# A five-layer graph GRU in fp16 pairs: the prologue rewritten, and the first four steps taking their own state's products first

### Which function is being tuned?

```python
h = jnp.maximum(_layernorm(x, axis=-1), 0.0)          # x: (32, 256, 128) fp32
A = (adj != 0).astype(x.dtype)                        # adj: (32, 256, 256)
for l in range(5):
    m = jnp.einsum('bnd,de->bne', h, weight[l])
    agg = jnp.einsum('bij,bid->bjd', A, m)
    gi = agg @ w_ih.T + b_ih
    gh = h @ w_hh.T + b_hh
    r = sigmoid(i_r + h_r); z = sigmoid(i_z + h_z)    # i_*, h_*: thirds of gi, gh
    n = tanh(i_n + r * h_n)
    h = (1.0 - z) * n + z * h
return x + h * nodemask[..., None]
```

### What does the change do?

The four preparing rounds become one straight program per engine. The weight maxima reach all partitions by three matmuls with a broadcast operand, so the scales are worked out on every partition and need no second product. Only layer 0's table V is complete before step 0; the tables of layers 1 to 4 are completed in steps 1 to 4, and the products for layers 3 and 4 stand at the ends of steps 2 and 3. Steps 0 to 3 take the nine products of the own state (for r, hn, z) ahead of the six with the aggregate; the next aggregate follows those six. The Relu and the high part of pairs 2 and 3 stand behind z in steps 0 and 1, and the sum of the first states moves from VectorE to GpSimd. What is not shown regroups the same operations into functions.

```diff
-            def setup(k):
-                if k == -PREP:
...
-                if k == -PREP + 1:
-                    pe.wait_ge(s_dve_own, OWN_MAX)
-                    for i in range(3):
-                        t = nc.tensor.transpose(p_s[0:1, i * 128:(i + 1) * 128], w_max[:, i:i + 1], ident[:, :])
-                    t.then_inc(s_pe_setup, 1)
-                    pe.wait_ge(s_setup_used, 1)
-                    for l in range(2):
-                        nc.tensor.matmul(p_v[l], wlT[:, l, :], ihT[:, :], start=True, stop=True
-                                         ).then_inc(s_pe_setup, 1)
-                    pe.wait_ge(s_ones, 1)
...
-                if k == -PREP + 2:
-                    nc.tensor.matmul(p_v[2], wlT[:, 2, :], ihT[:, :], start=True, stop=True
-                                     ).then_inc(s_pe_setup, 1)
...
+            def layer_weights(l):
+                nc.tensor.matmul(p_v[l], wlT[:, l, :], ihT[:, :], start=True, stop=True).then_inc(s_pe_setup, 1)
...
+            def start():
...
+                pe.wait_ge(s_copied, 1)
+                pe.wait_ge(s_max, 1)
+                for i in range(3):
+                    t = nc.tensor.matmul(p_r[:, i * D:(i + 1) * D], w_max[:, i:i + 1].to_broadcast([128, 128]),
+                                         ident[:, :], start=True, stop=True)
+                t.then_inc(s_pe_setup, 1)
+                pe.wait_ge(s_small_in, 48)
+                nc.tensor.transpose(p_rows, rows[:, :], ident[0:70, 0:70]).then_inc(s_pe_setup, 1)
+                pe.wait_ge(s_copied, 2)
+                layer_weights(0)
+                aggregate(-1)
+                pe.wait_ge(s_copied, 3)
+                layer_weights(1)
+                layer_weights(2)
...
@@ -381,6 +375,7 @@
                     wait(pe, s_a, pair + 1)
                     if k == 0:
                         pe.wait_ge(s_weights, 1)
+                        pe.wait_ge(s_bias, 1)
...
             def step(k):
-                if k < 0:
-                    setup(k)
...
-                if k < 0:
-                    aggregate(k)
-                if k == -1:
-                    pe.wait_ge(s_scales, 1)
-                    nc.tensor.matmul(p_v[3], wlT[:, 3, :], ihT[:, :], start=True, stop=True
-                                     ).then_inc(s_pe_setup, 1)
...
                     V = VT[:, layer, :, :]
-                    if k == 0:
-                        pe.wait_ge(s_weights, 1)
-                    if k == GP:
-                        pe.wait_ge(s_weights, L)
+                    if k < GSTEPS and k % GP == 0:
+                        wait(pe, s_weights, layer + 1)
+                    if k < GP:
+                        wait(pe, s_ht0, 16 * (pair + 1))
+                        wait(pe, s_r, k)
+                        products(p_r, 0, WT, (hi, lo), True, False)
+                        wait(pe, s_t, k)
+                        products(p_hn, 2, WT, (hi, lo), True, True).then_inc(s_phn, 1)
+                        wait(pe, s_z, k)
+                        products(p_z, 1, WT, (hi, lo), True, False)
+                        wait(pe, s_agglo, k + 1)
+                        products(p_r, 0, V, (ahi, alo), False, True).then_inc(s_pr, 1)
+                        products(p_z, 1, V, (ahi, alo), False, True).then_inc(s_pz, 1)
+                        aggregate(k)
+                        wait(pe, s_u, k)
+                        products(p_in, 2, V, (ahi, alo), True, True).then_inc(s_pin, 1)
+                        if k >= 2:
+                            wait(pe, s_weights, k)
+                            layer_weights(k + 1)
+                        return
...
@@ -445,43 +446,71 @@
                     wait(pe, s_z, k)
                     products(p_z, 1, WT, (hi, lo), True, False)
                     products(p_z, 1, V, (ahi, alo), False, True).then_inc(s_pz, 1)
-                    setup(k)
-                    if k == 0:
-                        pe.wait_ge(s_weights, 2)
...
+            start()
             run(pe, step)
...
         @block.scalar
...
-                if k == 2:
-                    hi_part(4, 10)
+            def relu(q, w, c):
+                return nc.scalar.activation(h0[w][:, c, :], xs[:, q, c, :], ACT.Relu,
+                                            bias=shift[w][:, c:c + 1], scale=rstd[w][:, c:c + 1])
+            def first_state(q, w):
+                wait(act, s_shift, q + 1)
+                wait(act, s_h0lo, before(q))
+                for c in range(CH):
+                    t = relu(q, w, c)
+                t.then_inc(s_x0, 1)
+            def first_hi(q, w):
+                wait(act, s_x0, q + 1)
+                nc.scalar.activation(hN[:, q, 0, :, :], h0[w][:, :, :], ACT.Copy).then_inc(s_h0hi, 1)
+            def aggregated_hi(k):
+                if real(k + 1):
+                    a, w = k + 1, (k + 1) % 2
+                    wait(act, s_agg, a + 1)
+                    wait(act, s_pin, a - 1)
+                    nc.scalar.activation(agg[w][:, 0, :], p_agg[w][:, :], ACT.Copy).then_inc(s_agghi, 1)
+            def start():
+                act.dma_start(ih_raw, w_ih.rearrange("(g f) e -> f g e", g=3)).then_inc(s_w_in[0], 16)
+                act.dma_start(hh_raw, w_hh.rearrange("(g f) e -> f g e", g=3)).then_inc(s_w_in[1], 16)
+                act.wait_ge(s_ones, 1)
+                nc.scalar.activation(warm[:, :], one[:, :], ACT.Sigmoid)
+                act.dma_start(rows[0:64, :], mask_v).then_inc(s_small_in, 16)
+                act.dma_start(rows[64:67, :], b_ih.rearrange("(g f) -> g f", g=3)).then_inc(s_small_in, 16)
+                act.dma_start(rows[67:70, :], b_hh.rearrange("(g f) -> g f", g=3)).then_inc(s_small_in, 16)
+                act.wait_ge(s_pe_setup, IH)
+                nc.scalar.activation(ihT[:, :], p_r[:, 0:G3], ACT.Copy).then_inc(s_copied, 1)
+                act.wait_ge(s_pe_setup, WL0)
+                nc.scalar.activation(wlT[:, 0, :], p_in[:, 0:D], ACT.Copy).then_inc(s_copied, 1)
+                first_state(0, 0)
+                first_hi(0, 0)
+                act.wait_ge(s_scales, 1)
+                act.wait_ge(s_pe_setup, HH)
+                nc.scalar.activation(WT[:, 0, :], p_hn[:, 0:G3], ACT.Copy, scale=scales[:, 1:2]).then_inc(s_whi, 1)
+                layer_weights_hi(0)
+                nc.scalar.activation(wlT[:, 1:L, :].rearrange("p l d -> p (l d)"), p_z[:, :], ACT.Copy
+                                     ).then_inc(s_copied, 1)
+                aggregated_hi(-1)
+                first_state(1, 1)
+                first_hi(1, 1)
+                layer_weights_hi(1)
             def candidate(o, i, cols):
...
                 if real(k):
                     if k == 0:
-                        hi_part(2, 7)
-                        hi_part(3, 9)
                         act.wait_ge(s_bias, 1)
...
+                aggregated_hi(k)
...
                     nc.scalar.activation(z[k % 2][:, :], p_z[:, :], ACT.Sigmoid, bias=bias_z[:, :],
                                          scale=scales[:, 2:3]).then_inc(s_z, 1)
-                if k >= 0:
-                    setup(k)
-                first_state(k, 0)
-                first_state(k, 1)
+                if k < GP - 2:
+                    first_state(k + 2, k % 2)
+                    first_hi(k + 2, k % 2)
+                if 1 <= k < GP:
+                    layer_weights_hi(k + 1)
...
+            start()
             run(act, step)
...
+            def weight_scales():
+                dve.wait_ge(s_pe_setup, MAX)
...
+                nc.vector.tensor_scalar(scales[:, 0:1], top[:, 4:5], S_V, None, ALU.mult)
+                nc.vector.tensor_scalar(scales[:, 2:3], top[:, 3:4], 1.0 / (S_V * S_AGG), None, ALU.mult
+                                        ).then_inc(s_scales, 1)
+                dve.wait_ge(s_scales, 1)
+            def layer_weights_lo(l):
...
+            def start():
+                dve.wait_ge(s_x_in[0], 16)
+                statistics(0, 0)
+                moments_of(0, 0)
+                dve.wait_ge(s_w_in[0], 16)
+                nc.vector.tensor_reduce(w_max[:, 0:1], ih_raw, AX.XY, ALU.max, apply_absolute_value=True)
+                dve.wait_ge(s_w_in[2], 16)
+                nc.vector.tensor_reduce(w_max[:, 1:2], w_raw, AX.XY, ALU.max, apply_absolute_value=True)
+                dve.wait_ge(s_w_in[1], 16)
+                nc.vector.tensor_reduce(w_max[:, 2:3], hh_raw, AX.XY, ALU.max, apply_absolute_value=True
+                                        ).then_inc(s_max, 1)
+                dve.wait_ge(s_x_in[1], 16)
+                statistics(1, 1)
+                weight_scales()
+                adjacency_tile(0, 0)
+                moments_of(1, 1)
+                dve.wait_ge(s_whi, 1)
+                nc.vector.scalar_tensor_tensor(WT[:, 1, :], p_hn[:, 0:G3], scales[:, 1:2], WT[:, 0, :],
+                                               ALU.mult, ALU.subtract)
+                layer_weights_lo(0)
+                aggregated_lo(-1)
```

(244 more changed lines are left out.)

114 lines of the change are left out of this document (17 added, 97 removed).

### What does the profiler show before the change?

The page is one execution under the profiler, slowest core; times in us unless marked ns, Lnnn a source line. Parts: engine busy times, 40 slices in busy tenths (PEclk is TensorE's granted clock), DMA queues, the critical chain, the costliest instruction groups (busy, mean ns, idle before and its releaser), DMA issues.

```text
span 409.3 us, 6634 instructions
## 1 busy us (share of the span) xinstructions
PE 392.1 (96%) x2125; PEld 209.7 (51%) x2125; DVE 349.2 (85%) x644; ACT 305.2 (75%) x490; POOL 267.9 (65%) x240
## 2 busy tenths in 40 slices
PE   4779999999999999999999999999999999999993
PEld 3335555555555555555555555555555555555552
DVE  5999988887988888889898898988889778787877
ACT  4766787878877697878787777879786776776762
POOL 2645756566768768676767768777867845455644
PEclk9999999999999999999999999999999999999998
DMA  7753556546444727465753466374633353423253
GB/s 209 203 88 64 130 88 142 82 126 117 90 79 88 171 52 179 64 144 85 169 71 79 101 119 153 85 173 53 155 59 71 81 92 60 80 51 54 51 78 103
DMA packets 125135, 42.35 MB, mean 103 GB/s; under 512 B 99046, under 2 KB 125100, under 8 KB 125100
## 3 DMA queue, kind: packets, MB, share of 16 engines
q1 hardware_dynamic: 123680, 41.24, 49.4%
q10 hardware_dynamic: 1420, 0.69, 0.6%
HBM read 13.34 MB, written 4.19 MB: 43 GB/s over the span
## 4 chain that ended last, share of the span: by engine, by line
PE 69%; POOL 10%; issue 10%; DVE 7%; ACT 2%; DMA 1%; DVEq 0%; POOLq 0%
PE p_agg L390 13%; PE p_z L417 6%; PE p_z L416 6%; PE p_z L415 6%; PE p_r L415 6%; PE p_r L417 6%; PE p_r L416 6%; POOL zh L860 5%; POOL hT L852 4%; PE p_hn L416 3%; PE p_hn L417 3%; PE p_hn L415 3%; PE p_in L417 3%; PE p_in L415 3%; PE p_in L416 3%
## 5 line engine op out<-in xcount | busy, mean ns | idle before, releaser
L852 POOL TENSOR_TENSOR hT<-h,hT 128x512 f16<-128x512 f32 x77 | 89.0, 1156 | 114.0 <-ACT hT L545 114.0
L860 POOL TENSOR_TENSOR zh<-z,h 128x512 f32<-128x512 f32 (+1 forms) x81 | 111.8, 1381 | 3.0 <-ACT z L497 1.9
L390 PE MATMUL p_agg<-A,hN 128*128 128x256 f16 x640 | 82.9, 273 | 0.3 <-POOL hN L820 0.2
L538 ACT ACTIVATE agg<-p_agg 128x512 f16<-128x512 f32 x80 | 47.7, 596 | 38.0 <-PE p_agg L390 37.6
L390 PEld LDWEIGHTS p_agg<-A,hN 128*128 128x128 f16 x640 | 62.5, 98 | 25.0 <-POOL hN L820 0.7
L720 DVE TENSOR_TENSOR ru<-ru,p_in 128x512 f32<-128x512 f32 (+1 forms) x81 | 54.9, 679 | 23.2 <-PE p_in L417 23.1
L551 ACT ACTIVATE z<-p_z,bias_z,scales 128x512 f32<-128x512 f32 x79 | 61.4, 777 | 10.3 <-PE p_z L417 10.2
L532 ACT ACTIVATE ru<-p_r,bias_r,scales 128x512 f32<-128x512 f32 x80 | 60.8, 760 | 0.2 <-PE p_r L417 0.2
L784 DVE SCALAR_TENSOR_TENSOR ru<-p_hn,bias_hn,ru 128x512 f32<-128x512 f32 x80 | 59.3, 742 | 0.5 <-ACT ru L532 0.5
L679 DVE TENSOR_TENSOR agg<-p_agg,agg 128x512 f16<-128x512 f32 x80 | 54.4, 681 | 0.0
L545 ACT ACTIVATE hT<-h 128x512 f16<-128x512 f32 x77 | 48.1, 624 | 4.4 <-DVE h L711 2.0
(11 more groups left out here) (137 smaller groups left out, 772.5 us busy)
## 6 DMA issues: line engine op xcount, KB each, us to landing
adj_in<-in_adj SPq DMA_DIRECT2D x16, 512.0 KB, 4.2
xs<-in_x SPq DMA_DIRECT2D x14, 256.0 KB, 4.5
out<-adj_in SPq DMA_DIRECT2D x14, 256.0 KB, 2.5
hN<-hT SPq DMA_TRANSPOSE x77, 3.0
xs<-in_x SPq DMA_DIRECT2D x1, 512.0 KB, 3.8
h<-in_L_gnn_weight SPq DMA_DIRECT2D x1, 320.0 KB, 5.1
hT<-hN SPq DMA_TRANSPOSE x16, 3.1
out<-adj_in ACTq DMA_DIRECT2D x1, 256.0 KB, 2.4
```

The lines of the kernel that those rows point to most:

```text
L390: t = nc.tensor.matmul(p_agg[w][:, b * N:(b + 1) * N], hN[:, pair, part, 2 * b + hf, :], A[:, pair, 2 * b + hf, :], start=(m == 0), stop=( ...
L852: nc.gpsimd.tensor_tensor(hT[:, pair, 1, :], h[:, pair, :], hT[:, pair, 0, :], ALU.subtract).then_inc(s_lo, 1)
L860: nc.gpsimd.tensor_tensor(zh[k % 2][:, cols], z[k % 2][:, cols], h[:, slot(k), cols], ALU.mult).then_inc(s_zh, 1)
```

### How fast was the old version?

| what | value |
|---|---|
| time, median of 3 | 411.21 us (410.91 to 411.24) |
| the profiled execution | 411.06 us, span 409.3 us |
| TensorE (PE) busy | 392.1 us, 96% of the span |
| VectorE (DVE) busy | 349.2 us, 85% |
| ScalarE (ACT) busy | 305.2 us, 75% |
| GpSimd (POOL) busy | 267.9 us, 65% |
| granted TensorE clock, mean | 0.996 |

### Did it help?

Run time went up by 0.7%.

The changed kernel takes 414.14 us (413.91 to 415.17 over four runs) against 411.20 us: ratio 1.007, 95% interval 1.0054 to 1.0085, 2.94 us slower. The profiled execution is the slowest of the four, 415.17 us with a span of 413.4 us, so its trace holds some 1.0 us more than the typical loss.

What follows compares the result with a forecast made beforehand. TensorE bounds the steady part from 45.70 us. Gains of 0.8 us at the start and about 3.4 us idle, less 0.8 us product and about 2.6 us waits, net 0.8 us: 410.4 us, range 409.0 to 411.8.

Steps and rivals of the forecast that it cites:

- The start: Prologue ahead of step 0: the first state's Relu, ready at 7.60 but begun at 8.43, start earlier; 0.8 us gained.
- The waits for pairs 2 and 3: Early steps: TensorE waits for these pairs' states where it waited for aggregates; about 2.6 us lost, 1.3 us each.
- The new order of products: Steps 0 to 3: nine own products first let step 0 begin before the aggregate completes; part of 3.4 us idle goes.
- The way to end slower that was named: GpSimd: fourth pair's low part queues behind zh; step 3 starts some 1.8 us later, giving 412.3 us; chance of slower 0.14.

### Why was the prediction wrong?

A gain of 0.8 us to 410.4 us was forecast; the kernel became 2.94 us slower (411.20 to 414.14), beyond the upper bound of 411.8 as well.

The main cause is TensorE's slow clock at the start. The rewritten prologue copies the transposed weights of layers 1 to 4 only after the scales, so the products for layers 1 and 2 can no longer fill the time ahead of the first aggregate. TensorE stood idle there for 1.72 us in the profiled execution, where the longest gap at that place had been 0.26 us. It ran at 1.2 GHz ahead of that gap and behind it, through the aggregate, two layer products and the first products of step 0. With six matmuls of no use put into that gap, and nothing else changed, the kernel took 411.88 us: 2.26 of the 2.94 us came back, and in the trace z of step 0 stood at 19.71 instead of 22.70.

- **The start.** The prediction counted 0.8 us gained because the first state's Relu could begin earlier. They did, and its transpose was issued at 11.09 instead of 11.98. But step 0 began 1.70 us later, at 17.05: the layer products for layers 1 and 2, 1.49 us each at half clock, stand ahead of it. This step failed: it followed the state's chain alone, and the sum has no term for TensorE's own work ahead of step 0 or for its clock. The gain of the chain itself was nearly right: with those two products moved behind steps 0 and 1, step 0 waited only for the state and began at 14.68, 0.67 us earlier than before the change. Where the products stood was not what counted most, since the kernel still took 413.29 us then.
- **The waits for pairs 2 and 3.** It was foreseen that TensorE would wait for states where it had waited for aggregates, with 1.3 us put down for each of two pairs. For pair 2 that was right in kind and too small: 1.2 us for its low part and 2.5 us for its transpose, both ahead of step 2. Pair 3 cost no wait of its own for its transpose in that execution. The size was missed in part because z of step 0, behind which pair 2's Relu stand, came late itself: at 22.70 with step 0 at half clock, against 19.71 with the gap filled, where the wait for pair 2's transpose was 1.28 us.
- **The clock after a wait.** The prediction priced a wait at its length. After the wait of 2.5 us ahead of step 2 the window from 31.20 to 36.00 ran at a mean of 0.64 of full clock. Filling this second gap alone gave 413.04 us, 1.10 us back, with single runs from 411.62 to 414.68; filling both gave 411.73, hardly more than the first alone. So the second gap seems to follow mostly from the first.
- **The new order of products.** Put alone into the kernel before, it took 411.20 us, the same as without it. That it can fill waits for aggregates was right (2.4 us of them before, 0.2 after); that this comes out as time was wrong. With the rewritten prologue kept and the old order of products put back, the kernel took 412.51 us, 1.63 us less than with both changes; the order may thus cost something behind the slow start, which no run separates from the clock.
- **The way to end slower that was named**, step 3 held up some 1.8 us by the fourth pair's low part (1.8 on the count of 410.4 makes 412.2, not the 412.3 written), was the right kind on the wrong pair: step 2 waited for the third. It left out the clock.

The late states are the second link: with the preparation of pairs 2 and 3 moved ahead on VectorE, GpSimd and ScalarE, their transposes issued one step earlier, and the rest left as changed, the kernel took 410.45 us, 0.2% faster than before the change. This fits a loss that needs both, a slow step 0 and states that hang behind its z, but does not show it, since its traced execution had full clock at step 0. Nor is a full clock there enough: with that preparation moved ahead on ScalarE and GpSimd alone, pair 2's statistics and shift staying as late as they were, step 0 ran at full clock in the traced execution and the kernel took 413.29 us, because pair 2's Relu, waiting for its shift, held up r of step 0.

What stays open: the rewritten prologue without filling matmuls showed full clock behind its gap in some profiled executions (gaps of 1.41, 1.74 and 1.79 us) and half clock in others (1.72, 1.84, 2.37). What stood ahead of the gap does not decide it either: the layer product there took 1.58 us, at half clock, ahead of 1.41, 1.72, 1.79 and 1.84. In the traced execution with the first gap filled, the clock was already full ahead of the filling matmuls; that they keep it full rests on the ten runs within 0.64 us (411.48 to 412.12), all below the four of the changed kernel (413.91 to 415.17), not on that trace.

### What carries over to other kernels?

When work is moved out of a prologue, see what filled TensorE's time there: a product that looked like a cost on the way may have kept the clock up for the steps behind it. Price a wait with what the matmuls behind it take, not by its length alone, and test it by filling the gap with matmuls whose result is overwritten. When first states are put behind a gate of a running step, they inherit every delay of that step.

### What did the hardware show that was not expected?

The same matmul of 512 columns came every 0.43 us (17.05 to 17.48) at the low level of the clock and every 0.21 us (22.66 to 22.87) at the high one. The Trainium skill's "TensorE: Matmul & The Clock Gate", section "Wait — 56ns, not 53.3ns?", states 426.7 and 215.7 ns from start to start for these two cases; the traces agree. Waits of 2.26, 2.50 and 2.86 us between running steps were each followed by half clock, those of 1.00 to 1.61 us were not. And more work on the busiest engine made the kernel 2.26 us faster.
